# Values of an attention block: turned once per iteration and placed by DMA, in place of a transpose per unit

**Trace summary.** How to read it: one execution, slowest core, us unless ns; L and a number is a source line. 1 busy time by engine, 2 the same in 40 slices (tenths; PEclk the granted TensorE clock), 3 DMA queues, 4 the chain that set the end, 5 groups by cost and what they waited for, 6 DMA issues and landing times.

```text
span 840.4 us, 38036 instructions
## 1 busy us (share of the span) xinstructions
PE 741.0 (88%) x12926; PEld 647.6 (77%) x12926; DVE 687.3 (82%) x3700; ACT 473.3 (56%) x1792; POOL 278.3 (33%) x692
## 2 busy tenths in 40 slices
PE   4466899999999999999999999999999998737985
PEld 2134899998899999998999999999999986515343
DVE  3845788888888888888988888888999977647695
ACT  2544366666666666666666666666565555115311
POOL 2330333334333333344333333333333341012440
PEclk9877599999999999999999999999999998655899
DMA  7100000000000000000000000000000000000000
GB/s 254 28 1 2 3 15 12 12 12 12 12 25 12 12 12 12 12 12 15 3 16 23 12 12 12 12 12 0 3 0 0 0 0 2 0 0 1 1 19 32
DMA packets 13185, 13.54 MB, mean 16 GB/s; under 512 B 2300, under 2 KB 12376, under 8 KB 13144
## 3 DMA queue, kind: packets, MB, share of 16 engines
q1 hardware_dynamic: 13144, 13.01, 5.0%
HBM read 11.96 MB, written 1.05 MB: 15 GB/s over the span
## 4 chain that ended last, share of the span: by engine, by line
PE 62%; DVE 21%; ACT 7%; issue 5%; POOL 2%; SPq 1%; DMA 1%; DVEq 0%; POOLq 0%; ACTq 0%
PE bank_A L1326 8%; PE bank_M L1313 6%; PE bank_S L1313 5%; PE bank_Z L1257 4%; PE bank_R L1275 4%; PE bank_O L1338 4%; PE bank_N L1285 4%; PE bank_P L1299 4%; PE bank_R L1257 3%; PE bank_A L1329 3%; PE bank_O L1337 2%; PE bank_R L1224 2%; DVE hp L860 2%; DVE nsum L860 2%; DVE ar_x L1008 2%
## 5 line engine op out<-in xcount | busy, mean ns | idle before, releaser
L500 POOL TENSOR_TENSOR qb<-qT,cf 128x128 f32<-128x128 f32 x256 | 120.0, 475 | 123.2 <-DVE hp L891 90.7
L1326 PE MATMUL bank_A<-Cm,pr 128*128 128x64 f32 x768 | 128.8, 277 | 0.5 <-ACT As L614 0.3
L1326 PEld LDWEIGHTS bank_A<-Cm,pr 128*128 128x128 f32 x768 | 106.8, 193 | 18.0 <-DVE Cm L930 1.2
L614 ACT COPY As<-bank_A 128x192 f32<-128x192 f32 (+1 forms) x256 | 88.1, 344 | 37.5 <-PE bank_A L1329 35.8
L1257 PE MATMUL bank_Z<-hp,whp 128*128 128x32 f16 x2048 | 93.1, 184 | 0.0
L1338 PE MATMUL bank_O<-As 128*128 128x64 f32 x512 | 92.7, 263 | 0.0
L1275 PE MATMUL bank_R<-hp,whp 128*128 128x32 f16 x2192 | 84.5, 182 | 8.5 <-DVE hp L891 6.0
L1285 PE MATMUL bank_N<-hp,whp 128*128 128x16 f16 x2048 | 89.4, 173 | 0.0
L598 ACT ACTIVATE tz<-zsum 128x8 f32<-128x8 f32 x256 | 53.8, 210 | 45.4 <-DVE zsum L860 45.4
L1338 PEld LDWEIGHTS bank_O<-As 128*128 128x128 f32 x512 | 78.9, 194 | 0.4 <-issue 0.2
L1313 PE MATMUL bank_S<-ar_k,qb 128*128 128x128 f32 (+1 forms) x256 | 74.4, 373 | 5.0 <-POOL qb L500 4.9
(11 more groups left out here) (348 smaller groups left out, 2180.6 us busy)
## 6 DMA issues: line engine op xcount, KB each, us to landing
ar_att<-in_L_ffn_wg SPq DMA_DIRECT2D x8, 256.0 KB, 2.6
ar_att<-in_L_ffn_wu SPq DMA_DIRECT2D x8, 256.0 KB, 2.7
ar_att<-in_L_ffn_wd SPq DMA_DIRECT2D x8, 256.0 KB, 2.7
xtb<-in_x SPq DMA_DIRECT2D x4, 256.0 KB, 5.0
out<-ar_v SPq DMA_DIRECT2D x32, 32.0 KB, 1.8
ar_whh<-in_L_cond_W_hh SPq DMA_DIRECT2D x1, 768.0 KB, 4.5
ar_wih<-in_L_cond_W_ih SPq DMA_DIRECT2D x1, 768.0 KB, 6.2
cf<-in_consts SPq DMA_DIRECT2D x1, 571.0 KB, 4.8
```

Of the source, the lines that this page charges most:

```text
L500: g.tensor_tensor(qb[:, n % 4], qT[:, h, :, b].unsqueeze(1).broadcast_to([P, SM, U]), C["qmask"].unsqueeze(2).broadcast_to([P, SM, U]), AL ...
L614: a.copy(As[:, p, 0:w], bA[:, 0:w]).then_inc(at_cp, 1)
L1326: mm(bA[:, c * 64:(c + 1) * 64], pr[:, n % 2, c * P:(c + 1) * P], Cm[:, n % 2], start=True, stop=True)
```

**Starting point.**

| | us |
|---|---|
| time, median of 3 | 837.18 |
| the profiled execution: its own time | 842.43 |
| its span | 840.4 |
| TensorE busy, share of the span | 88% |
| VectorE busy, share of the span | 82% |
| ScalarE, GpSimd busy | 56%, 33% |
| 250 to 350 us (first half): TensorE, VectorE busy | 94.83, 88.12 of 100 |
| 500 to 600 us (second half): TensorE, VectorE busy | 99.03, 89.51 of 100 |
| granted clock in these two stretches | 0.98, 1.00 |
| on the chain in the second half: mix of step 6 ends | 503.28 |
| its step 7 begins | 503.38 |
| mix of the next step 0 begins (two matmuls, 0.39 long together) | 508.15 |

**Computes.**

```python
h = gru_scan(cond_2048, x)                 # 4 sequences of 256 steps, state 256
q, k, v = h @ Wq, h @ Wk, h @ Wv           # 16 heads; q, k in two halves of 8 lanes, v has 16 lanes
q, k = rope(q), rope(k)
attn1 = causal_softmax(q1, k1) @ v
attn2 = causal_softmax(q2, k2) @ v
x = x + rms_norm(attn1 - lam * attn2) * (1 - LAMBDA_INIT) @ Wo
x = x + moe_ffn(norm_with_block_attention(x))   # eight experts, ternary weights
```

**Change tried.** The projection's 64 new value columns are turned by two TensorE transposes in step 3. ScalarE copies the 32 rows (8 tokens x 4 sequences) that hold the values from PSUM to `vst`, and four DMAs, one for each sequence, place them in `vk`, a table with keys on partitions. The DMAs of an iteration wait until the mixes of the iteration before have been done, and the first mix of the iteration's units waits for the DMAs. The transposes in `turn`, the copy of the turned block in `turned`, `values` on GpSimd and the table `v0` with its transposes and copies are gone. The mix of unit 0 moves from step 7 to step 0 of the next iteration, together with that of unit 1; VectorE's product for both is one instruction in step 1, and both sums follow there. SyncE's loads of weights, a loop before, are written out between the DMAs of the values.

```diff
--- before.py
+++ after.py
@@ -156,8 +156,8 @@
         rp = sb("rp", [P, 2, 4, COLS])
         qT = sb("qT", [P, KC, U, B])
         kT = view(ar_k, 0, [KC, B, T])
-        vT = view(ar_v, 0, [KC, B, T])
-        v0 = sb("v0", [P, B, KC, P])
+        vk = view(ar_v, 0, [2, B, KC, P])
+        vst = sb("vst", [P, KC * P])
         qb = sb("qb", [P, 4, SM, U])
         selL = sb("selL", [P, 64])
         pr = sb("pr", [P, 2, T])
@@ -167,7 +167,7 @@
         Cm = sb("Cm", [P, 2, 64])
         As = sb("As", [P, 2, 256])
         AT = sb("AT", [P, KC, COLS])
-        om = sb("om", [P, 2, 8, U])
+        om = sb("om", [P, 2, KC, 8, U])
         AA = view(ar_att, 0, [KC, TOK])
         AN = view(ar_att, KC * TOK, [KC, TOK])
         rms = view(ar_x, 0, [4, 512])
@@ -317,10 +317,27 @@
             whole = lambda w: w.rearrange("o (c p) h -> p (o c) h", p=P)
             dst = wraw[:].rearrange("p (c h) -> p c h", c=KC)
             sp.dma_start(dst, whole(wg[0:1])).then_inc(wld, 16)
-            for i, w in enumerate((wg, wu, wd)):
-                with sp.Fori(1 if i == 0 else 0, E) as e:
-                    sp.wait_ge(w_mul, e * U + i * U * E)
-                    sp.dma_start(dst, whole(w[bass.ds(e, 1)])).then_inc(wld, 16)
+            def next_weights(m):
+
+                sp.wait_ge(w_mul, m * U)
+                sp.dma_start(dst, whole((wg, wu, wd)[m // E][m % E:m % E + 1])).then_inc(wld, 16)
+
+            def place_values(i):
+
+                sp.wait_ge(v_cp, i * U)
+                if i > 1:
+                    sp.wait_ge(o_mm, (i - 1) * U)
+                at = (i - 1) * U
+                for b in range(B):
+                    sp.dma_start(vk[at % P:at % P + U, at // P, b, :, :].rearrange("t h f -> t (h f)"),
+                                 vst[3 * COLS + b:P:B, :]).then_inc(v_in, 16)
+
+            for i in range(1, NBLK + 1):
+                if 2 <= i <= HALF:
+                    next_weights(i - 1)
+                if HALF + 2 <= i <= 3 * E + 1:
+                    next_weights(i - 2)
+                place_values(i)
             for j in range(NT):
                 sp.wait_ge(res_rdy, j + 1)
                 for b in range(B):
@@ -486,11 +503,6 @@
                 g.tensor_tensor(qT[:].rearrange("p s t b -> p s (t b)"), rp[:, 0, 0:KC], rp[:, 1, 0:KC],
                                 ALU.add).then_inc(kv_rdy, 2)
                 pool.wait_ge(kv_rdy, v(0))
-
-            def values(i, v):
-                past(pool, at_mm, v(-8))
-                for s in range(KC):
-                    g.tensor_copy(vT[:, s, :, bass.ds(i * U - U, U)], tb(qkv[:, 4 + s, :])).then_inc(v_rdy, 4)
 
             def queries(v, s, n, recurrence):
                 b, h = at_unit(n)
@@ -523,8 +535,6 @@
                         queries(v, s, un[0], recurrence)
                     if s == 3 and recurrence:
                         refill(i, v, 0, ga_used, ga_rdy)
-                    if s == 5 and L:
-                        values(i, v)
                 if recurrence:
                     refill(i, v, 1, gb_used, gb_rdy)
                 if Lp:
@@ -608,7 +618,7 @@
                              accum_out=lsum[:, p:p + 1]).then_inc(ex, 1)
 
             def turned(v, s, n, L):
-                p, w = n % 2, 64 * (L // P) + P
+                p, w = n % 2, 64 * (L // P)
                 act.wait_ge(at_mm, v(s - L_T - 7))
                 past(act, o_mm, v(s - L_T - 9))
                 a.copy(As[:, p, 0:w], bA[:, 0:w]).then_inc(at_cp, 1)
@@ -663,9 +673,11 @@
                             a.copy(wsum[:], bA[:, 256:257]).then_inc(w_sum, U)
                     if w is not None and s in (4, 5):
                         round_weights(v, s, w)
-                    if L == T and Lp == P and 3 <= s < 3 + B:
-                        act.wait_ge(v0_mm, s - 2)
-                        a.copy(v0[:, s - 3], bP[:, 0:D].rearrange("p (h d) -> p h d", h=KC)).then_inc(v0_cp, 1)
+                    if s == 3 and L:
+                        act.wait_ge(v_tr, v(0))
+                        if not (isinstance(i, int) and i == 1):
+                            act.wait_ge(v_in, i * 16 * B - 16 * B)
+                        a.copy(vst[3 * COLS:P, :], bP[3 * COLS:P, 256:512]).then_inc(v_cp, U)
 
                     if not recurrence and L and s < 2:
                         if s == 0:
@@ -905,7 +917,7 @@
             def add_values(v):
 
                 dve.wait_ge(qk_rd, v(0))
-                past(dve, v_rdy, v(-8))
+                past(dve, v_tr, v(-8))
                 nc.vector.tensor_reduce(qkv[:, 4:6], parts[:, 4:6], AX_X, ALU.add).then_inc(proj_rd, U)
                 nc.vector.stream_shuffle(rot[:].rearrange("p m c -> p (m c)"),
                                          qkv[:, 0:4, :].rearrange("p m c -> p (m c)"), swap).then_inc(rot_rdy, U)
@@ -931,17 +943,21 @@
 
             def own_products(v, s, n, L):
 
+                x = KC if n == 1 else 1
                 dve.wait_ge(o_mm, v(s - L_P - 7))
-                TT(om[:, n % 2], bO[:, 0:64].rearrange("p (h q) -> p h q", h=8),
-                   C["hmask"].unsqueeze(2).broadcast_to([P, 8, U]), ALU.mult).then_inc(o_rd, 1)
+                TT(om[:, n % 2, 0:x].rearrange("p x h q -> p (x h) q"),
+                   bO[:, 0:x * 64].rearrange("p (h q) -> p h q", q=U),
+                   C["hmask"][:, 0:x * 8].unsqueeze(2).broadcast_to([P, x * 8, U]), ALU.mult).then_inc(o_rd, x)
 
             def own_sums(v, s, n, L):
                 b, h = at_unit(n)
                 dve.wait_ge(o_rd, v(s - L_P - 7))
-                if n == 0:
+                if n == 1:
                     past(dve, aa_rdy, v(-16))
-                nc.vector.tensor_reduce(AT[:, h].rearrange("p (q b) -> p q b", b=B)[:, :, b],
-                                        om[:, n % 2].rearrange("p h q -> p q h"), AX_X, ALU.add).then_inc(att_done, 1)
+                for x in range(0 if n == 1 else h, h + 1):
+                    nc.vector.tensor_reduce(AT[:, x].rearrange("p (q b) -> p q b", b=B)[:, :, b],
+                                            om[:, n % 2, x if n == 1 else 0].rearrange("p h q -> p q h"), AX_X,
+                                            ALU.add).then_inc(att_done, 1)
 
             def expert_scale(i, v, s, w):
 
@@ -964,6 +980,8 @@
                 late = L == T or (L == 0 and Lp == T)
                 for s in range(U):
                     own = unit(s, L_P, L, Lp)
+                    if own and own[0] == 0:
+                        own = None
                     if recurrence:
                         gates(v, s, side_by_side(s, L, Lp))
                     un = unit(s, L_T, L, Lp)
@@ -1291,6 +1309,7 @@
             def project(v, ms):
 
                 if ms[0] == 0:
+                    past(pe, v_cp, v(-8))
                     pe.wait_ge(hist_rdy, v(1))
                     past(pe, rot_rdy, v(-8))
                 for m in ms:
@@ -1320,31 +1339,36 @@
                 b, h = at_unit(n)
                 pe.wait_ge(c_rdy, v(s - L_T - 7))
                 past(pe, at_cp, v(s - L_T - 8))
-                if n == 0:
-                    pe.wait_ge(v_rdy, v(0))
                 for c in range(L // P):
-                    mm(bA[:, c * 64:(c + 1) * 64], pr[:, n % 2, c * P:(c + 1) * P], Cm[:, n % 2], start=True,
-                       stop=True)
-                o = 64 * (L // P)
-                nc.tensor.transpose(bA[:, o:o + P], vT[:, h, b, L - P:L], ident).then_inc(at_mm, 1)
+                    last = mm(bA[:, c * 64:(c + 1) * 64], pr[:, n % 2, c * P:(c + 1) * P], Cm[:, n % 2], start=True,
+                              stop=True)
+                last.then_inc(at_mm, 1)
 
             def mix(v, s, n, L):
                 b, h = at_unit(n)
-                w = 64 * (L // P)
+                to = bO[:, 64:128] if n == 1 else bO[:, 0:64]
                 pe.wait_ge(at_cp, v(s - L_O - 7))
-                past(pe, o_rd, v(s - L_O - 8))
-                if L > P:
-                    mm(bO[:, 0:64], v0[:, b, h, :], As[:, n % 2, 0:64], start=True, stop=False)
-                mm(bO[:, 0:64], As[:, n % 2, w:w + P], As[:, n % 2, w - 64:w], start=(L == P),
-                   stop=True).then_inc(o_mm, 1)
-
-            def first_values(b):
-
-                if b >= 1:
-                    pe.wait_ge(v0_cp, b)
+                if n > 1:
+                    pe.wait_ge(o_rd, v(s - L_O - 8))
+                for c in range(L // P):
+                    last = mm(to, vk[:, c, b, h, :], As[:, n % 2, c * 64:(c + 1) * 64], start=(c == 0),
+                              stop=(c == L // P - 1))
+                last.then_inc(o_mm, 1)
+
+            def first_mixes(i, v, L):
+
+                pe.wait_ge(v_in, i * 16 * B - 16 * B)
+                past(pe, o_rd, v(-16))
+                mix(v, -1, 0, L)
+                mix(v, 0, 1, L)
+
+            def turn_values(v):
+
+                pe.wait_ge(proj_rd, v(0))
                 for h in range(KC):
```

(31 more changed lines are left out.)

**After the run.** The edit cost 3.2% of the run time.

The changed kernel takes 862.62 us, the median of four runs (861.61 to 870.77), against 836.90 us before (four runs, 834.15 to 838.83): a ratio of 1.0321, 95% interval 1.0264 to 1.0378. It is 3% slower, where 830 us had been forecast. The profiled execution has a span of 860.4 us, against 840.4 us.

A forecast was written before the change was run, and what follows sets the result against it. TensorE was taken to bound the kernel from 440 us on, busy 99% of the time. Gains of 5 us (second half), 2 us (first half) and 1 us (middle) made 8 us, less 1 us for waits: 830 us, between 821 and 843.

The forecast's parts named there:

- work taken from TensorE can cost no time: Some 250 units: removed transposes counted only as gain, 22 us in all if TensorE alone set the time, a good third expected.
- a transpose gives back 0.12 us: Each unit's mix: one transpose removed takes 0.12 us off TensorE's chain; steps 0, 1, 2 and 7 give that each.
- the recurrence is hardly shorter than a plain step: Second half: a plain step takes 2.25 us and the state is ready just before the next, so plain steps give little.
- moving a mix from step 7 to step 0 is free: Steps 7 and 0: no cost booked for moving unit 0's mix; step 7 booked as giving 0.12 us.
- the DMAs would nearly be in time: Moved mix of unit 0: fourth transfer lands near 3.7 us, TensorE comes about 4.2 us after step 6; 1 us allowed in all.
- The strongest way to the other side: Value transfers land later, near 4.8 us after the mix; each iteration stalls 0.5 us, time about 845 us.
- the first half gains 2 us: First half: 0.1 to 0.2 us an iteration, 2 us, because VectorE's chain binds more and gets one more sum in step 1.

**Why the prediction was wrong.**

The kernel was forecast at 830 us, 5 us to be gained in the second half of the iterations, 2 us in the first and 1 us between them, less 1 us for waits. It took 862.6, against 836.9 before. The main cause is TensorE's clock in the first half. Without the per-unit transposes the granted clock fell to half (from 2.4 to 1.2 GHz) in 10 of 15 iterations, mostly for some 7 us, where it fell in one before; the mean clock from 150 to 390 us was 0.86 in place of 0.99, and the 15 iterations took 300.8 us instead of 282.4: +18.4 us. Taking the transposes, and the copying of what they made, out of the kernel before, with no mix moved and no DMA, gave the same, clock 0.86, 302.8 us for these iterations, 856.2 us in all. Putting back, as dummies, only four of the eight transposes of an iteration, in steps 2 to 5, of which the last two hold TensorE's waits, brought the clock to 1.00, these iterations to 283.3 us, and the kernel to 849.6 us. The other four, in steps 6, 7, 0 and 1, where TensorE does not wait, brought the clock to 0.92 and left the kernel at 861.6 us. The second cause is the moved mix, +5.7 us in the second half where 5 us were to be gained.

- **That work taken from TensorE can cost no time** was taken for granted; this is the step that failed. The prediction summed 0.12 us per transpose, took a part of that as gain in both halves, and put what the removal does to the clock at nothing without a reason. An iteration at full clock takes 18.82 us in the changed kernel against 18.77 before; the same iteration with a stretch at half clock takes 20.48. The Trainium skill, "TensorE: Matmul & The Clock Gate", Part 1 ("The HAM clock gate"), puts it as "the default state is throttled, and activity releases the throttle"; the trace agrees in that the clock falls (from 1.00 to a mean of 0.62 over 1.7 us, then 0.50) right behind the stretch in which TensorE waits for the recurrence. Part 4 ("PE-mode transpose") of the same page of the Trainium skill says of transpose mode that it "doesn't count as PE-busy the same way". By that, putting back four of the float32 transposes of this kernel, which the records list as MATMUL, should not have helped the clock; it raised it from 0.86 to 1.00. So here the measurement decides otherwise, unless the transposes act only by shifting the other matmuls in time, which no run separates.
- **That a transpose gives back 0.12 us** where TensorE sets the pace was more than twice too much: it gave 0.05 us. In the second half the transpose and the mix together took 0.50 us before, the mix alone takes 0.45 us now. These are the rows of the kernel before (timeline, start and length):

```profile
500.37 0.28 PE L1329 MATMUL bank_A<-cf,ar_v 128*128 128x128 f32 x1
500.48 0.33 PE L1337 MATMUL bank_O<-As,v 128*128 128x64 f32 x2
500.65 0.39 PE L1338 MATMUL bank_O<-As 128*128 128x64 f32 x2
500.87 0.18 PE L1228 MATMUL bank_Z<-gblk,SI 128*128 128x24 bf16 x1
```

  and of the changed kernel:

```profile
507.97 0.61 PE L1354 MATMUL bank_O<-As,ar_v 128*128 128x64 f32 x4
508.42 0.18 PE L1246 MATMUL bank_Z<-gblk,SI 128*128 128x24 bf16 x1
```

  Before, the first two matmuls of a mix advanced by 0.085 us each (500.48 to 500.65), now all four by 0.11 us. Their weight loads may have run beside the long transpose; no run tested it.
- **That the recurrence is hardly shorter than a plain step** was right, though the 2.25 us read for a plain step was one of the short ones (steps 2 to 6 took 2.23 to 2.61 us). With the transposes taken out and no mix moved, the second half took 293.3 us instead of 294.0, and TensorE waited 0.22 us for the state at the end of step 3, where it had not waited. But the prediction still booked 0.12 us for each of steps 0, 1, 2 and 7: in the kernel without the transposes steps 1 and 2 gave 0.07 and 0.05 us, steps 0 and 7 nothing, and step 3, without any new work, lost more than they gave (2.58 us instead of 2.36).
- **That moving a mix from step 7 to step 0 is free** was implied and is wrong. Step 7 lasts 2.44 us, with or without a mix, because the state is ready only 2.38 us after its start in both kernels, and step 0 grows from 2.81 to 3.15 us. With the move alone step 0 took 3.22 us, the second half 302.5 us, +8.5 us, and the kernel 851.3 us. The whole change is at +5.7 us in the second half. So the two parts do not add up: the missing transposes gave 0.7 us by themselves, and the whole change is 2.9 us shorter there than the move alone.
- **That the DMAs would nearly be in time** was right. The forecast gave them 3.7 us of 4.2 available. An issue held the queue 0.62 us where 0.59 had been read from other transfers, and in the iteration read the first mix began 4.6 us after the mix of step 6, as step 7 was no shorter; when the transfers land the trace does not tell. TensorE waited for them in three places for 2.3 us in all, and without any DMA the kernel took 860.7 us, within 2 us of the changed one. The strongest way to the other side was named as late DMAs, and that was not it: the kernel is slower for a reason that the prediction had not on its list.
- **That the first half gains 2 us** was wrong with the clock and without it: at full clock an iteration there is 0.05 us longer than before, so even then the gain would have been nil.

What stays open: whether the moved mix alone costs some of the clock as a rule (0.95 in the one execution with a trace, the slowest of four), and what decides about a fall. Iterations with the same 410 matmuls went both ways in the changed kernel, and the kernel before, busy for nearly the same time in the thin steps, had one fall in 15 iterations. With the clock back at 1.00 the kernel still took 849.6 us, 9.5 us more than the kernel before on that chip: +0.9 us in the first half, +5.5 us in the second, and a rest of some 3 us, most of it behind the last iteration, where such differences also come and go between executions.

**What to carry to other kernels.**

Read the granted clock by stretch before taking work from TensorE: where it already waits in a recurrence and the clock just holds, the work that goes may be what held it, and busy time will not show the loss. Here a step that ended on the chain of the recurrence gave nothing back for the mix taken out of it, while the step that received the mix paid nearly in full (0.41 us of its 0.45 us with the move alone). When a change removes work, time the removal alone before building what replaces it.

**What the runs showed that was not expected.**

- Leaving out 256 transposes and the copying of what they made, and adding nothing, made a kernel 2.0% slower (856.2 against 837.4 us, ratio 1.0129 to 1.0278).
- 64 dummy transposes of a constant, in four chosen steps of 16 iterations, made the changed kernel 13 us faster (849.6 against 862.6 us; as they were not measured side by side, the ratios to the kernel before say it better, 1.0111 and 1.0321). The same 64 in the four other steps, measured side by side with them, left it at 861.6 us.
- In two iterations of the changed kernel in which the clock fell (291 to 332 us), TensorE's matmuls waited for other engines 2.0 us in all, and never longer than 0.4 us at a time. The clock fell here without any longer pause.
